# A gated state-space block with a mixture of experts on eight cores: dt's copy moved ahead, the first history step in halves, fillers and splits moved

## The diff under test

The copy of the transposed dt stands ahead of the second full decay on ScalarE, and `first_own(1)` behind the tail. The first history step has two PSUM banks, two semaphores and two exponentials, one for each half of the channels. GpSimd makes `zn` behind the first history step. TensorE does the states of step 3 ahead of the D products and of the first addition. Two more zero products stand about the small products with one and eight rows, half of the six between them, and one more ahead of the norm's transposes. On ScalarE `split_high_down(1)` moves behind the norm, `split_high(4)` behind the first two silus, and `split_high_down(2)` behind the first `keep_hidden`.

```diff
-FILL_START, FILL_CONV, FILL_U, FILL_SOFTPLUS, FILL_DT, FILL_STEP, FILL_NORM = 8, 4, 0, 1, 1, 1, 7
+FILL_START, FILL_CONV, FILL_U, FILL_SOFTPLUS, FILL_DT, FILL_STEP, FILL_NORM = 8, 6, 0, 1, 1, 1, 8
+        def first_args(h):
+            return ps[:, (4, 7)[h], 0:PAIR * P]
...
# GpSimd
-            pool.wait_ge(z_rstd, 1)
-            (zn of both halves)
             def leave(s):
-                pool.wait_ge(ET_ready, s)
                 for h in range(H):
+                    pool.wait_ge(ET_first, h + 1)
...
             leave(1)
+            pool.wait_ge(z_rstd, 1)
+            (zn of both halves)
             leave_both(2)
# ScalarE
             full_decay(0)
             first_own(0)
-            full_decay(1)
             act.wait_ge(dtT_psum, 1)
             nc.scalar.activation(dtT[:, :], pdtT, ACT.Copy).then_inc(dtT_kept, 1)
-            first_own(1)
+            full_decay(1)
             (tail)
+            first_own(1)
             (duT)
-            hist_decay(1)
+            for h in range(H):
+                act.wait_ge(args_first, h + 1)
+                nc.scalar.activation(ET[:, 0, h, :, :].rearrange("p k d -> p (k d)"),
+                                     first_args(h), ACT.Exp).then_inc(ET_first, 1)
...
             split_high(3)
-            split_high_down(1)
             (norm)
             nc.scalar.activation(x2[:, :], xp, ACT.Copy).then_inc(x2_kept, 1)
-            split_high(4)
+            split_high_down(1)
...
             silu(1)
-            split_high_down(2)
+            split_high(4)
             for c in range(CHUNKS):
                 keep_hidden(c)
+                if c == 0:
+                    split_high_down(2)
# TensorE
             ins.then_inc(Wc_ready, 1)
+            keep_awake(7, FILL_CONV // 2)
             for h in range(H):
                 mm(pv(h), dtw[0:1, 2, h * P:(h + 1) * P], ones[:, :], start=True, stop=False)
-            keep_awake(7, FILL_CONV)
+            keep_awake(7, FILL_CONV - FILL_CONV // 2)
...
-                ins = exponents(1, h)
-            ins.then_inc(args_ready, 1)
+                exponents(1, h).then_inc(args_first, 1)
...
             states(2)
-            (Y zeroed, D products)
             for s in range(2, STEPS):
...
                 if s == 2:
+                    states(3)
+                    (Y zeroed, D products)
                     add_products(0)
                 add_products(s - 1)
...
-                if s + 1 < STEPS:
+                if 2 < s < STEPS - 1:
                     states(s + 1)
```

More of the change, by code:

```diff
@@ L246, in build @@
         dA0_ready, dA0_cut, driven0, scanned0 = sem("dA0_ready"), sem("dA0_cut"), sem("driven0"), sem("scanned0")
+        args_first, ET_first = sem("args_first"), sem("ET_first")
         args_ready, ET_ready, ED_ready, S_ready = (sem("args_ready"), sem("ET_ready"), sem("ED_ready"),
@@ L346, in _ @@
                                     c2("D").unsqueeze(2).to_broadcast([P, H, P]), ALU.mult).then_inc(diagD_ready, 1)
-            pool.wait_ge(z_rstd, 1)
-            for h in range(H):
-                nc.gpsimd.tensor_scalar(zn[:, h, :], xzs[:, h, 0:T], mv1[:, h, 0:1], rs1[:, h:h + 1], ALU.subtract,
-                                        ALU.mult).then_inc(zn_ready, 1)
             def leave(s):
-                pool.wait_ge(ET_ready, s)
                 for h in range(H):
+                    pool.wait_ge(ET_first, h + 1)
                     nc.gpsimd.tensor_tensor(
@@ L361, in leave_both @@
             def leave_both(s):
-                pool.wait_ge(ET_ready, s)
+                pool.wait_ge(ET_ready, s - 1)
                 nc.gpsimd.tensor_tensor(
@@ L370, in _ @@
             leave(1)
+            pool.wait_ge(z_rstd, 1)
+            for h in range(H):
+                nc.gpsimd.tensor_scalar(zn[:, h, :], xzs[:, h, 0:T], mv1[:, h, 0:1], rs1[:, h:h + 1], ALU.subtract,
+                                        ALU.mult).then_inc(zn_ready, 1)
             leave_both(2)
@@ L483, in hist_decay @@
             def hist_decay(s):
-                act.wait_ge(args_ready, s)
+                act.wait_ge(args_ready, s - 1)
                 nc.scalar.activation(ET[:, s - 1, :, :, :].rearrange("p h k d -> p (h k d)"), args(s),
@@ L535, in split_high_down @@
                 else:
-                    act.wait_ge(args_ready, STEPS - 1)
+                    act.wait_ge(args_ready, STEPS - 2)
                 nc.scalar.activation(wd_parts(c)[:, 0, :, :], wd[:, c * CM:(c + 1) * CM, :],
@@ L900, in exponents @@
                     pe.wait_ge(duT_kept, 1)
-                elif s > 2:
-                    pe.wait_ge(ET_ready, s - 2)
+                elif s == 3:
+                    pe.wait_ge(ET_first, H)
+                elif s > 3:
+                    pe.wait_ge(ET_ready, s - 3)
                 i = PAIR * (s - 1)
-                return mm(args(s)[:, h * PAIR * P:(h + 1) * PAIR * P], tail[:, h, :],
+                return mm(first_args(h) if s == 1 else args(s)[:, h * PAIR * P:(h + 1) * PAIR * P], tail[:, h, :],
                           diagA[:, h, i:i + PAIR, :].rearrange("p k d -> p (k d)"), start=True, stop=True)
@@ L951, in _ @@
             states(2)
[L953 to L958, removed]
             for s in range(2, STEPS):
@@ L967, in _ @@
                 if s >= STEPS - 2:
-                    pe.wait_ge(ET_ready, STEPS - 1)
+                    pe.wait_ge(ET_ready, STEPS - 2)
                     keep_awake(4, 2)
@@ L972, in _ @@
                 if s == 2:
+                    states(3)
+                    mm(Y, zeros[:, :].to_broadcast([P, P]), zeros[:, :].to_broadcast([P, DI]), start=True, stop=True,
+                       skip_group_check=True)
+                    pe.wait_ge(diagD_ready, 1)
+                    for h in range(H):
+                        mm(Y[:, h * P:(h + 1) * P], u[:, h, T:L], diagD[:, h, :], start=False, stop=True,
+                           skip_group_check=True)
                     add_products(0)
```

## What the kernel has to compute

```python
# x (4, 256, 256), ctx (4, 256, 128); d_inner 256, 16 states, 4 taps, rank 8
x1 = silu(conv(ctx @ in_proj.T) + conv_b)             # u
dt_low, B, C = split(x1 @ x_proj.T)
dt = softplus(dt_low @ dt_proj.T + dt_b);  A = -exp(A_log)
state = state * exp(dt * A) + (dt * u) * B            # scan over 256 tokens
y = (sum_n state * C + D * u) * silu(layernorm(x))
x = x + tanh(g0) * y
h = layernorm(x); w = softmax(top8(h @ gate.T))       # 32 experts, 96 units each
x = x + tanh(g1) * sum_e w_e * ((silu(h @ Wg_e) * (h @ Wu_e)) @ Wd_e)
```

## Baseline

| what | us |
|---|---|
| median of the timed runs | 78.15 |
| the profiled execution, its time | 78.54 |
| its span on the slowest core, core 7 | 76.8 |
| spans of cores 0 to 7 | 72.8, 75.5, 76.6, 72.9, 76.6, 73.5, 73.4, 76.8 |
| mean granted TensorE clock of cores 0 to 7 | 1.000, 0.954, 0.955, 1.000, 0.955, 0.999, 1.000, 0.956 |
| core 7: TensorE / GpSimd / VectorE / ScalarE busy | 68.4 / 57.3 / 54.8 / 52.1 |
| core 7: eight u products (L837) begin, span | 9.73, 3.51 (idle 0.52 before) |
| core 0: the same | 8.59, 1.97 (idle 0.61 before) |
| core 7: GpSimd zn (L349) | 18.63, for 1.57 |
| core 7: GpSimd begins the first history step (L356) | 20.98 |
| core 7: VectorE's seven scans (L691) begin | 23.19, 25.71, 28.72, 31.67, 34.19, 36.70, 38.62 |
| core 7: mean of the norm ready (L734), ScalarE's Ln begins (L552) | 42.81, 43.45 |
| core 7: norm's transposes (L989) begin | 44.54 (idle 1.82 before) |

### Its profile

How to read it: one execution, slowest core, us unless ns; L and a number is a source line. 1 busy time by engine, 2 the same in 40 slices (tenths; PEclk the granted TensorE clock), 3 DMA queues, 4 the chain that set the end, 5 groups by cost and what they waited for, 6 DMA issues and landing times.

```text
span 76.8 us, 1345 instructions; the slowest of 8 cores (72.8 to 76.8 us)
## 1 busy us (share of the span) xinstructions
PE 68.4 (89%) x427; PEld 48.9 (64%) x427; DVE 54.8 (71%) x116; ACT 52.1 (68%) x107; POOL 57.3 (75%) x63
## 2 busy tenths in 40 slices
PE   5999899986989999999969259999999999999950
PEld 2366277956867899897735045466867768687840
DVE  1016790889958977999996378379995989985640
ACT  3318473996697995759999869556989884743400
POOL 2033994299589999564599999999699999999000
PEclk9999956999999999999999997589999999999999
DMA  0999998999999999896000000000000000000001
GB/s 2 266 152 224 304 307 288 349 320 297 319 336 343 382 326 301 320 344 260 15 0 0 0 0 0 0 0 0 0 0 0 9 0 0 0 0 0 0 0 68
DMA packets 2438, 10.62 MB, mean 138 GB/s; under 512 B 376, under 2 KB 888, under 8 KB 2176
## 3 DMA queue, kind: packets, MB, share of 16 engines
q1 hardware_dynamic: 2416, 10.52, 43.8%
q10 hardware_dynamic: 16, 0.02, 0.4%
HBM read 10.41 MB, written 0.13 MB: 137 GB/s over the span
## 4 chain that ended last, share of the span: by engine, by line
PE 68%; ACT 17%; DVE 5%; issue 3%; POOL 2%; DVEq 0%; POOLq 0%; ACTq 0%
PE ps L1036 10%; PE ps L1013 8%; PE ps L1012 8%; PE ps L904 7%; PE ps L1016 7%; ACT early L526 7%; PE ps L914 6%; PE ps L814 5%; PE ps L837 4%; PE ps L1025 3%; PE ps L822 2%; ACT dA L455 2%; PE ps L924 2%; ACT ET L486 2%; ACT dA L492 1%
## 5 line engine op out<-in xcount | busy, mean ns | idle before, releaser
L306 POOL TENSOR_TENSOR diagA<-ident,Aneg 128x256 f32<-128x256 f32 x14 | 8.2, 612 | 4.0 <-DVE Aneg L596 4.0
L814 PE MATMUL ps<-zeros 128*128 128x512 bf16 x31 | 10.2, 445 | 0.9 <-POOL zeros L295 0.9
L388 POOL TENSOR_TENSOR early<-wgu,early 128x768 f16<-128x768 f32 x6 | 9.7, 1642 | 0.8 <-ACT early L526 0.8
L364 POOL TENSOR_TENSOR ET<-ET,duT 128x512 f32<-128x512 f32 x6 | 7.6, 1270 | 2.8 <-ACT ET L486 2.8
L786 DVE SCALAR_TENSOR_TENSOR softplus<-ps,we,softplus 128x96 f32<-128x96 f32 x32 | 7.9, 306 | 2.5 <-PE ps L1016 2.5
L691 DVE TENSOR_TENSOR_SCAN X<-dA,ps 128x512 f32<-128x512 f32 x7 | 8.5, 1215 | 1.4 <-PE ps L914 1.4
L492 ACT ACTIVATE dA<-dt,Aneg 128x127 f32<-128x127 f32 x28 | 8.8, 390 | 0.0
L394 POOL TENSOR_TENSOR dA<-wd,dA 128x768 f16<-128x768 f32 x4 | 8.0, 2006 | 0.0
L394 POOL TENSOR_TENSOR diagA<-wd,diagA 128x768 f16<-128x768 f32 x4 | 8.0, 2002 | 0.0
L914 PEld LDWEIGHTS ps<-Bh,ET 128*128 128x128 f32 x56 | 6.9, 191 | 1.2 <-issue 1.0
L904 PE MATMUL ps<-diagA,tail 128*128 128x256 f32 x28 | 7.6, 393 | 0.0
(11 more groups left out here) (155 smaller groups left out, 170.4 us busy)
## 6 DMA issues: line engine op xcount, KB each, us to landing
wgu<-w_gu SPq DMA_DIRECT2D x8, 768.0 KB, 17.6
wd<-w_dn SPq DMA_DIRECT2D x2, 1536.0 KB, 19.8
pk<-first SPq DMA_DIRECT2D x1, 280.0 KB, 3.6
xzs<-xz SPq DMA_DIRECT2D x1, 256.0 KB, 3.3
pk<-later SPq DMA_DIRECT2D x1, 193.0 KB, 5.2
xrs<-xr SPq DMA_DIRECT2D x1, 128.0 KB, 15.0
out<-softplus SPq DMA_DIRECT2D x1, 128.0 KB, 1.8
ident<-eye SPq DMA_DIRECT2D x1, 64.0 KB, 3.4
```

The lines of the kernel that those rows point to most:

```text
L306: nc.gpsimd.tensor_tensor(diagA[:, h, i:i + PAIR, :], ident[:, :].unsqueeze(1).to_broadcast([P, PAIR, P]), Aneg[:, h * NS + PAIR * s:h * N ...
L388: nc.gpsimd.tensor_tensor(lo.rearrange("p k c -> p (k c)"), wgu[:, c, w, :, :].rearrange("p k c -> p (k c)"), hi.rearrange("p k c -> p (k ...
L814: ins = mm(ps[:, bank, :], zeros[:, :].to_broadcast([P, P]), zeros[:, :].to_broadcast([P, 512]), start=True, stop=True, skip_group_check=True)
```

## Forecast, written ahead of the run

The end was taken to be set by the chain through the history steps into the norm and by TensorE's clock on the slowest cores: 78.15 - 1.2 (chain) - 1.4 (clock) = 75.6 us, range 73.9 to 77.3.

## Timing with the edit

Run time went up by 3.5%.

The changed kernel takes 80.97 us (median of 4, 80.83 to 81.06) against 78.16 us (78.15 to 78.46): a ratio of 1.0346, 95% interval 1.0311 to 1.0381. It is slower by 2.8 us.

A forecast was written before the change was run, and what follows sets the result against it.

The forecast's parts named there:

- the one on the clock: TensorE's clock on the slowest cores: the early low stretch goes, counted as 1.4 us; the late one of 1.6 stays.
- two stretches of low clock: Core 7 at 0.52 of the clock from 9.5 to 13 us, costing about 1.5, and 0.66 from 46 to 51, about 1.6.
- One more low stretch, from shifted phases: Slowest core: the clock drops for one more stretch of 1.6 us, eating the 1.2, at 78.5 us; chance of slower 0.07.
- The wait that was counted as GpSimd's alone: GpSimd behind the first history step: zn (1.57 us) takes back nearly all of its 1.2 us earlier start, for its own queue.
- The gain of the chain: History steps into the norm: earlier dt copy, halves, reordering and moved down split together give about 1.2 us.
- the term for the order: states(3) ahead of skip products and first additions, about 1.3 us of TensorE: VectorE's scans close up by about 1.4 us.
- The gaps of up to 3.0 us: VectorE's scans in the history steps: up to 3.0 us apart for 2.6 us of work.
- The second down split: ScalarE ahead of the norm: taking away this 0.83 us operation lets the norm's logarithm begin earlier, another 0.6 us gained.
- The early clock: TensorE, core 7, 9.5 to 13 us: fillers between the small products hold the clock, counted as 1.4 us gained.
- The late stretch: TensorE, core 7, 46 to 51 us at 0.66 of the clock: costs about 1.6 us, keeps most of its idle, left in.

## Review

### Why the prediction was wrong

The forecast was 75.6 us, faster by 2.5; measured were 80.97, slower by 2.8.

**The main cause: TensorE's clock in the history steps.** The change has TensorE make the states of step 3 ahead of the zeroing of Y, the D products and the first additions, and has GpSimd make zn between steps 1 and 2, so that TensorE waits 0.94 us ahead of the states of step 2. With both in place, the granted clock falls from full (2.4 GHz) to half (1.2 GHz) on seven of eight cores, for 3.4 to 10.2 us between 22 and 34 us. From the first transpose of dt to the norm's transposes (the middle, from here on) a core that keeps its clock takes 27.82 us, and one that falls 29.45, 31.1 or up to 32.7: the longest fall costs 4.9 us, and the slowest core sets the time. In the changed kernel, four zero products put into the wait gave 78.06 us, and TensorE's order of before put back 78.36. Each part alone makes the old kernel slower: the new order alone gave 80.56 us (ratio 1.0447, 1.0396 to 1.0497), zn's place alone 82.88 us (80.92 to 83.74, against 77.05 to 78.83 for the kernel before). With both undone and all else as changed the kernel took 76.58 us against 77.32, and in its profile no core fell in the history steps.

**How the two share it.** On the three cores with the longest falls the clock went down at 22.2 to 23.7 us, behind the wait and before the states of step 2 were through, which is before the place where the new order departs from the old. On these cores the new order did not start the fall; it goes with a longer one. All six falls in the history steps that began so early under the new order, in three kernels, lasted 10.2 us; the two under the order of before lasted 3.4 and 6.8. Other falls, such as all four with the order alone in the kernel before, began behind the states of step 2, where the D products had stood. Why the clock falls on one core and not on another with the same list stays open.

**The step that failed** is the one on the clock. It priced two stretches of low clock that the trace already showed, one to go and one to stay, and put no term on the stretch between them, which was at full clock. The reordering was priced by the order of the work alone: states of step 3 earlier, about 1.3 us of D products and additions out of their way. What those products did for the clock was not looked at. One more low stretch, from shifted phases, was named as the way to a slower time, for 1.6 us and with a chance of 0.07; it came at up to three times that price (4.9 us), and the runs tie it to the reordering and to zn's move. Whether shifted phases had a part in it, no run shows.

**The wait that was counted as GpSimd's alone.** The prediction saw that zn's 1.57 us go into GpSimd's list behind step 1, and held that this takes back nearly all of the 1.2 us of that step for GpSimd. It did not carry this on to TensorE, which then has nothing to do ahead of step 2. At full clock the middle is 27.82 us with zn behind step 1 and 26.97 with zn ahead: this move alone costs 0.85 us even where no clock is lost.

**The gain of the chain**, put at 1.2 us, was 0.55 us in the kernel as changed (27.82 against 28.37 us at full clock), because of that move. With zn and the order both put back it was 1.36 us (27.01), which leaves dt's copy, the halves and the down split as its sources; of these only the last was undone by itself. That this comes near the 1.2 is in part luck, since the term for the order was far too large: the prediction let VectorE's scans close up by about 1.4 us, and from the first scan to the last it was 0.4 (15.03 against 15.42 us, both with zn ahead and at full clock). The gaps of up to 3.0 us that it named were two, 3.01 and 2.95 us in a row of 2.52, so they held 0.9 us at most. To the norm the order adds 0.04 us (26.97): ScalarE's splits then end last, and the logarithm begins 0.45 us behind the mean instead of 0.10. The second down split, put at 0.6 us, was worth 0.73 (with zn ahead and the splits in the old order the middle was 27.70).

**The early clock**, put at 1.4 us: the slowest core reaches its first transpose of dt 1.48 us sooner (14.86 against 16.34). But that the fillers did it is not shown: two other cores of the changed kernel still lose clock there, and over all the profiles of this case 14 cores of 48 do with the added fillers and 13 of 32 with the old ones. The late stretch, which the prediction left in at 1.6 us, did not come on the slowest cores 4 and 5; no run shows why.

**A loss not foreseen, in the experts.** At full clock the last stage, from the norm's transposes to the end, went from about 30.8 to about 31.55 us. The timeline of core 4, changed kernel (its lines stand by time):

```profile
52.60 1.65 POOL L397 TENSOR_TENSOR dA<-wd,dA 128x768 f16<-128x768 f32 x1
...
52.93 2.13 DVE L780 TENSOR_TENSOR early<-wgu,early 128x768 f16<-128x768 f32 x1
...
55.41 0.32 PE L1021 MATMUL ps<-early,xhi 128*128 128x384 f16 x1 [0.82 <-DVE early L780]
```

And of core 0, kernel before:

```profile
46.36 1.64 POOL L394 TENSOR_TENSOR dA<-wd,dA 128x768 f16<-128x768 f32 x1
...
47.54 1.28 DVE L773 TENSOR_TENSOR early<-wgu,early 128x768 f16<-128x768 f32 x1
```

VectorE's low half of chunk 2 ends 0.81 us after GpSimd's operation does (55.06 and 54.25), and in the kernel before, where it started 1.18 us into GpSimd's instead of 0.33, 0.82 us after it too (48.82 and 48.00): it took 2.13 and 1.28 us, longer by the time that it started sooner. So it stands still while GpSimd's runs. TensorE now waits 0.82 us for it. With ScalarE's splits put back (and zn ahead of step 1) it still took 2.08 us, so they are not the cause; that the shorter way to the norm shifted VectorE against GpSimd's list fits, and is argued only. This is not what made the kernel slower: its slowest core takes 31.66 us there, where the old slowest one lost clock and took 32.26.

The Trainium skill, "SBUF — State Buffer", section "SBUF: two separate sides", states that a VectorE operation with two SBUF inputs and a GpSimd operation that reads SBUF share a port pair as an exclusive lock, for the whole instruction; the 0.81 and 0.82 us agree.

### What to carry to other kernels

Products that seem to be in the way may be what holds TensorE's clock: before they are moved, read the granted clock of the stretch and ask what TensorE will do in it afterwards, on every core, since the slowest sets the time. A busy share of 100% says nothing of it: two stretches of 12 us, both fully busy, held 102 matmuls at full clock and 58 at 0.57 of it. One clean execution is no proof either: with zn alone put back the profiled execution took 76.18 us with no fall in the history steps, and others of the same kernel took 79.2 and more with cores at a lower mean clock (0.934). The lowest mean clock over all cores and executions tells more than the median.

### What had not been expected of the hardware

- The clock fell with no wait. In a kernel with zn ahead of step 1, the splits of before and the new order, core 3 was busy 5.85 of 6 us from 16 to 22 us and 12.00 of 12 from 22 to 34, with single waits of 0.15 us at most in the history steps, and had 0.57 of the clock in the second stretch. The fall began at 22.1 us, while the states of step 2 ran. From 18 us to the fall TensorE did two groups of exponents, the states of step 1 and the first of step 2 (a step's states are eight products of one column each). The Trainium skill, "TensorE: Matmul & The Clock Gate", section "HAM oscillation — how this bites in real kernels", tells of falls that waits for data cause. That is what the move of zn alone showed (a wait of 1.32 us, then half clock on all eight cores); in this kernel there was no such wait, so here the measurement decides: a full list is no guard.
- Falls of one stage differ in length: about 3.4 us in the old order behind a wait of 1.32 us, 3.4 and 6.8 us in it behind one of 0.94 us, and up to 10.2 us in the new order. What in the order decides it was not tried further; four zero products ahead of the states of step 2 were enough to leave one fall of 3.4 us where there had been seven falls.
- The same list falls on some cores and not on others, and in some executions and not in others: with zn alone put back, the slowest core had between 0.934 and 0.977 as its mean clock, and the time went from 76.18 to 79.45 us.
